# Windowed attention in a fused model: key and query products as four 64x64 tiles in one score bank pair, the exchange of the two images by DMA, and a new order in ScalarE's list

**Trace summary.** The page is one execution under the profiler, slowest core; times in us unless marked ns, Lnnn a source line. Parts: engine busy times, 40 slices in busy tenths (PEclk is TensorE's granted clock), DMA queues, the critical chain, the costliest instruction groups (busy, mean ns, idle before and its releaser), DMA issues. The chain is left out here.

```text
span 1931.7 us, 44396 instructions
## 1 busy us (share of the span) xinstructions
PE 1604.2 (83%) x15576; PEld 635.8 (33%) x15576; DVE 1357.3 (70%) x1933; ACT 1348.5 (70%) x2676; POOL 1303.1 (67%) x1474
## 2 busy tenths in 40 slices
PE   7699997969999889868777677777776587799999
PEld 2365653215566523312222222222221122233332
DVE  5588885138888632799999999999999624612111
ACT  6588887668888776866776667776665477555555
POOL 4776674066777431599999999999999613444443
PEclk9799998989999899876667776767765699899999
DMA  2000000000000000556665555666555000122221
GB/s 80 4 6 9 5 7 2 1 4 6 6 9 6 3 1 1 120 128 135 134 134 126 119 119 130 135 134 133 125 119 119 22 1 1 35 60 66 68 70 46
DMA packets 62381, 117.27 MB, mean 61 GB/s; under 512 B 19360, under 2 KB 39136, under 8 KB 61920
## 3 DMA queue, kind: packets, MB, share of 16 engines
q1 hardware_dynamic: 62176, 114.56, 26.0%
HBM read 97.30 MB, written 17.23 MB: 59 GB/s over the span
## 5 line engine op out<-in xcount | busy, mean ns | idle before, releaser
L1487 POOL TENSOR_TENSOR mb_hc<-mb_hst,mb_crep 128x396 f32<-128x396 f32 x512 | 516.2, 1027 | 39.6 <-DVE mb_hst L1443 34.8
L1443 DVE TENSOR_TENSOR_SCAN mb_hst<-mb_da,mb_carry,mb_dr 128x396 f32<-128x396 f32 x448 | 456.9, 1020 | 0.0
L1307 ACT ACTIVATE mb_da<-mb_rep,a_t 128x396 f32<-128x396 f32 x512 | 304.1, 618 | 150.4 <-DVE mb_hst L1443 143.2
L1429 DVE TENSOR_TENSOR mb_dr<-mb_rep,mb_brep 128x396 f32<-128x396 f32 x512 | 279.2, 545 | 5.6 <-issue 5.3
L1257 PE MATMUL mb_ysum<-mb_hc,pack_mamba 128*32 128x396 f32 x1024 | 163.5, 723 | 107.3 <-POOL mb_hc L1487 106.9
L499 POOL TENSOR_TENSOR at_km<-at_kf,pack_base 128x784 f32<-128x784 f32 x128 | 192.2, 1515 | 48.2 <-ACT at_kf L744 48.2
L1690 ACT ACTIVATE me_hid<-me_ps,pack_moe 128x396 f32<-128x396 f32 x256 | 137.2, 588 | 121.7 <-PE me_ps L1624 121.7
L1678 POOL TENSOR_TENSOR me_xm<-y,me_spread 128x396 f32<-128x396 f32 x128 | 119.9, 939 | 137.0 <-PE me_ps L1624 122.1
L1245 PE MATMUL mb_brep<-mb_bc,pack_mamba 32*128 32x396 f32 x256 | 159.0, 710 | 27.7 <-DVE mb_dr L1429 26.7
L240 POOL TENSOR_TENSOR cn_sq<-cn_xs 128x396 f32<-128x396 f32 x82 | 69.8, 853 | 164.3 <-DVE cn_xs L212 163.9
L771 ACT ACTIVATE at_pt<-at_tp 98x512 f32<-98x512 f32 x256 | 137.8, 590 | 26.8 <-PE at_tp L610 26.6
(11 more groups left out here) (217 smaller groups left out, 3233.3 us busy)
## 6 DMA issues: line engine op xcount, KB each, us to landing
mb_rep<-dt_rows SPq DMA_DIRECT2D x128, 396.0 KB, 6.6
mb_crep<-c_rows SPq DMA_DIRECT2D x128, 198.0 KB, 8.4
dt_rows<-mb_dtu SPq DMA_DIRECT2D x32, 396.0 KB, 2.4
me_spread<-pick_rows SPq DMA_DIRECT2D x30, 396.0 KB, 5.1
out_dram<-me_tok SPq DMA_DIRECT2D x32, 99.0 KB
tx_w<-txt_w_dram SPq DMA_DIRECT2D x12, 129.0 KB, 2.0
pack_swin<-swin_dram SPq DMA_DIRECT2D x2, 649.5 KB, 5.8
pack_mamba<-mamba_dram SPq DMA_DIRECT2D x1, 1040.5 KB, 8.4
```

What stands on the lines that cost most here:

```text
L1307: act.activation(da[:, g % DAB, :], rep[:, k % 2, w % 4, 0, :], ACT.Exp, scale=p["A"][:, w:w + 1]).then_inc(decay, 1)
L1429: dve.tensor_tensor(dr[g % DRB][:, :CH], rep[:, k % 2, w % 4, 1, :], brep[g4 % 2][:, :CH], ALU.mult).then_inc(driven, 1)
L1443: dve.tensor_tensor_scan(hst[:, g % HSB, :], da[:, g % DAB, :], dr[g % DRB][:, :CH], before, ALU.mult, ALU.add).then_inc(scanned, 1)
L1487: pool.tensor_tensor(hc[:, g % HCB, :], hst[:, g % HSB, :], crep[:, k % 2, w // 4, :], ALU.mult).then_inc(hc_done, 1)
```

**Old kernel.**

| what | value |
|---|---|
| median of 3 runs | 1929.51 us |
| the profiled execution: its own time, its span | 1933.52 us, 1931.7 us |
| PE, DVE, ACT, POOL busy, share of the span | 83%, 70%, 70%, 67% |
| first attention stage, first to last score product | about 77 to 302 us |
| second attention stage | about 431 to 658 us |
| DMA packets over the whole program | 62381, 117.27 MB |
| mean granted TensorE clock, share of full | 0.85 |

**Reference program.**

```python
xw = _window_partition(h)                      # windows of 49 tokens, 64 channels
qkv = (xw @ qkv_w.T + qkv_b).reshape(B_, N, 3, NH, HD).transpose(2, 0, 3, 1, 4)
q, k, v = qkv[0], qkv[1], qkv[2]
attn = einsum('bhnd,bhmd->bhnm', q * SCALE, k) + rel_pos_bias   # + mask when shifted
attn = softmax(attn, axis=-1)
o = einsum('bhnm,bhmd->bhnd', attn, v).transpose(0, 2, 1, 3).reshape(B_, N, C)
o = o @ proj_w.T + proj_b
```

**Patch.** The keys and queries of a row are made together by `kq_products`: four matmuls of 64x64 weights, one for each quadrant of the TensorE array, into the bank pair `scores[:, 1]` instead of `gp`. Keys and queries of image A and B must both leave on the partitions of their image, so a quadrant off the diagonal reads the other image's channels. The second twin of `xw` therefore no longer repeats its own image but holds the other one: GpSimd stages one twin, and two SBUF-to-SBUF DMAs a row (64 partitions x 8 windows x 49 floats each) write the other; for the first row of a stage VectorE copies it. The products stand in TensorE's list in the slot of the second quarter, ahead of the third quarter's scores. Both copies out stand in ScalarE's slot of the second quarter, with the exponential between them, and the exponentials stand ahead of the value and projection copies and the text steps. The first-quarter rule for the biased scores (written to `e` in SBUF, not back to PSUM) now holds for the second quarter too. The two memsets at the start of a stage move from GpSimd to VectorE.

```diff
...
+        def twin(half, j, t):
+            return xw[64 * half:64 * half + 64, j, :].rearrange("p (w t m) -> p w t m", w=NW, t=2)[:, :, t, :]
...
         def value_slots(j, half, odd):
...
         def value_rows(half, odd):
-            return scores[0:2 * WN, 0, half, :].rearrange("p (w h d) -> p w h d", w=NW, d=2 * HD)[:, :, :, odd * HD:odd * HD + HD]
+            return scores[0:2 * WN, 0, half ^ odd, :].rearrange("p (w h d) -> p w h d", w=NW, d=2 * HD)[:, :, :, odd * HD:odd * HD + HD]
...
                 def stage(k, j, c):
...
                     for part in window_parts(shifted, j, k):
-                        for twin in range(2):
-                            last = pool.tensor_copy(window_view(xw[:, j, :], part, twin), image_view(xn, j, part))
+                        last = pool.tensor_copy(window_view(xw[:, j, :], part, 0), image_view(xn, j, part))
                     last.then_inc(staged, 1)
...
-                pool.memset(qf[:, :, ROW:], 0.0).then_inc(zeroed, 1)
-                pool.memset(vb[:, :, :, :], 0.0).then_inc(zeroed, 1)
                 def prep(c):
                     stage(0, 0, 0)
+                    mask_heads(0, 0, 0)
                     stage(0, 1, 1)
-                    for q in range(4):
+                    for q in range(1, 4):
                         mask_heads(0, 0, q)
...
             @block.tensor
             def _(pe):
-                def one_of_twins(j):
-                    return xw[:, j, :].rearrange("p (w t m) -> p w t m", w=NW, t=2)[:, :, 0, :]
...
-                def k_product(j, c):
-                    pe.wait_ge(staged, CREDIT + BC + c + 1)
-                    if c in (1, 2):
-                        pe.wait_ge(q_out, CREDIT + BC + c)
-                    elif c > 2:
-                        pe.wait_ge(proj_out, CREDIT + BC + c - 2)
-                    pe.matmul(gp[:, :ROW], p["wk"], one_of_twins(j), start=True, stop=True).then_inc(k_mm, 1)
...
-                def q_product(j, c):
-                    pe.wait_ge(k_out, CREDIT + BC + c + 1)
-                    pe.matmul(gp[:, :ROW], p["wq"], one_of_twins(j), start=True, stop=True).then_inc(q_mm, 1)
+                def kq_products(j, c):
+                    if c == 0:
+                        pe.wait_ge(first_exchanged, blk + 1)
+                    else:
+                        pe.wait_ge(exchanged, 32 * ((NCH - 1) * blk + c))
+                        pe.wait_ge(biased, CREDIT + BQ + 4 * (c - 1) + 2)
+                    for half in range(2):
+                        rows, weights = slice(64 * half, 64 * half + 64), p["wq"] if half else p["wk"]
+                        for image in range(2):
+                            m = pe.matmul(scores[64 * image:64 * image + 64, 1, half, :ROW], weights[rows, rows],
+                                          twin(half, j, half ^ image), start=True, stop=True)
+                    m.then_inc(kq_mm, 1)
...
                     pe.wait_ge(k_masked, CREDIT + BQ + g + 1)
-                    if q == 2:
+                    if q >= 2:
                         pe.wait_ge(biased, CREDIT + BQ + g + 1 - 2)
...
                         pe.wait_ge(vt_out, CREDIT + 2 * (BC + c + 1))
+                    if q == 3 and not is_last(c):
+                        pe.wait_ge(k_out, CREDIT + BC + c + 2)
+                        pe.wait_ge(q_out, CREDIT + BC + c + 2)
                     for w in range(2):
...
                     if s == 1:
-                        pe.wait_ge(k_out, CREDIT + BC + c + 2)
+                        pe.wait_ge(proj_out, CREDIT + BC + c - 1)
                         pe.wait_ge(text.step, CREDIT + b + text.ADD)
...
                     if s == 2:
-                        pe.wait_ge(q_out, CREDIT + BC + c + 2)
                         pe.wait_ge(text.step, CREDIT + b + text.SQUARE)
...
                     if s == 5 and base is not None:
-                        pe.wait_ge(k_out, CREDIT + BC + c + 2)
+                        pe.wait_ge(proj_out, CREDIT + BC + c - 1)
                         pe.wait_ge(text.weights, 16 * (6 * blk + k))
...
                 def prep(c):
-                    pe.wait_ge(zeroed, CREDIT + 2 * (blk + 1))
-                    k_product(0, 0)
-                    q_product(0, 0)
+                    kq_products(0, 0)
+                    pe.wait_ge(zeroed, CREDIT + 2 * blk + 1)
                     score(0, 0, 0)
...
                         transposes(cb, qb)
-                    if q == 2 and ahead:
-                        text_read(k, 4 * j + 2)
-                        q_product(1 - j, c + 1)
                     if q == 3 and not is_first(c):
                         text_read(k, 4 * j + 3)
-                        projection(c - 1, c + 1 if ahead else None)
+                        projection(c - 1)
+                    if q == 1 and ahead:
+                        kq_products(1 - j, c + 1)
                     if q < 3:
...
                         values(jb, cb, qb)
-                    if q == 0 and ahead:
-                        k_product(1 - j, c + 1)
                     if q == 2:
...
                 def k_copy(j, c):
-                    act.wait_ge(k_mm, CREDIT + BC + c + 1)
+                    act.wait_ge(kq_mm, CREDIT + BC + c + 1)
                     act.wait_ge(k_masked, CREDIT + BQ + 4 * (c - 1))
-                    act.activation(kf[:, j, :], gp[:, :ROW], ACT.Identity, bias=p["bk"]).then_inc(k_out, 1)
+                    act.activation(kf[:, j, :], scores[:, 1, 0, :ROW], ACT.Identity, bias=p["bk"]).then_inc(k_out, 1)
...
                 def q_copies(j, c):
-                    act.wait_ge(q_mm, CREDIT + BC + c + 1)
+                    act.wait_ge(kq_mm, CREDIT + BC + c + 1)
                     act.wait_ge(s_mm, CREDIT + BQ + 4 * (c - 1))
-                    act.activation(qf[:, j, 0:ROW], gp[:, :ROW], ACT.Identity, scale=HD ** -0.5,
+                    act.activation(qf[:, j, 0:ROW], scores[:, 1, 1, :ROW], ACT.Identity, scale=HD ** -0.5,
                                    bias=p["bq_scaled"][:, :]).then_inc(q_out, 1)
...
                 def vt_copy(j, c):
...
                     act.wait_ge(vt_mm, CREDIT + BC + c + 1)
+                    act.wait_ge(zeroed, CREDIT + 2 * (blk + 1))
                     act.wait_ge(pv_mm, CREDIT + 8 * (BC + c - 1))
...
                 def prep(c):
-                    act.wait_ge(zeroed, CREDIT + 2 * (blk + 1))
                     k_copy(0, 0)
...
                         pt_copy(cb, qb, 1)
-                    if q == 2 and ahead:
+                    if q == 1 and ahead:
+                        k_copy(1 - j, c + 1)
+                    if not (is_first(c) and q == 0):
+                        exponential(*quarter_before(c, q))
+                    if q == 1 and ahead:
                         q_copies(1 - j, c + 1)
...
                         proj_copy(1 - j, c - 1)
-                    text_steps(k, 4 * j + q)
-                    if not (is_first(c) and q == 0):
-                        exponential(*quarter_before(c, q))
                     if q == 0:
                         vt_copy(j, c)
-                    if q == 0 and ahead:
-                        k_copy(1 - j, c + 1)
+                    text_steps(k, 4 * j + q)
                     if q == 0:
                         text_affine(k, 4 * j)
-                    if q == 1:
+                    if q == 2:
                         text_from_bank(k, 4 * j + 1)
...
             @block.vector
             def _(dve):
                 def with_bias(q):
-                    return e[:, q] if q == 0 else scores[:, q % 2, :, :NH * WN]
+                    return e[:, q] if q < 2 else scores[:, q % 2, :, :NH * WN]
...
                     dve.wait_ge(s_mm, CREDIT + BQ + g + 1)
-                    if q == 0:
+                    if q < 2:
                         dve.wait_ge(t_mm, CREDIT + BQ + g + 1 - 4)
...
                 def centre(c, q):
...
                     dve.wait_ge(maxed, CREDIT + BQ + g + 1)
-                    if q > 0:
+                    if q >= 2:
                         dve.wait_ge(t_mm, CREDIT + BQ + g + 1 - 4)
...
-                schedule(lambda c: None, slot, finish, dve)
+                def prep(c):
+                    dve.memset(qf[:, :, ROW:], 0.0).then_inc(zeroed, 1)
+                    dve.wait_ge(staged, CREDIT + BC + 1)
+                    for half in range(2):
+                        m = dve.tensor_copy(twin(half, 0, 1), twin(1 - half, 0, 0))
+                    m.then_inc(first_exchanged, 1)
+                    dve.memset(vb[:, :, :, :], 0.0).then_inc(zeroed, 1)
...
+                schedule(prep, slot, finish, dve)
...
             @block.sync
             def _(sp):
-                for layer in range(6 * blk, 6 * blk + 6):
+                def exchange(c):
+                    sp.wait_ge(staged, CREDIT + BC + c + 1)
+                    for half in range(2):
+                        sp.dma_start(twin(half, c % 2, 1), twin(1 - half, c % 2, 0)).then_inc(exchanged, 16)
```

(21 more changed lines are left out.)

**Forecast.** TensorE was taken to set the pace in the attention stages, VectorE and ScalarE close behind. Row savings of 21 us plus 7 us at stage starts made 28 us, so 1929.5 - 28 = about 1902 us, range 1888 to 1921.

**Effect.** The kernel now needs 1.1% more time.

The changed kernel takes 1952.86 us, the median of 4 runs (1945.20 to 1958.89), against 1931.3 us for the kernel before in the same comparison. The ratio is 1.0106, with a 95% interval of 1.0089 to 1.0122: it is slower by about 21 us (the two medians differ by 21.6 us), where I had forecast 28 us less.

The account below looks back on a forecast made before the run.

Parts of the forecast that it names:

- A row drops the two products for keys and queries: TensorE, each attention row: key and query products of 0.87 us each give way to four score-form tiles of 0.82 us.
- Of the 0.92 us, 0.65 are gained in each of 32 rows: Attention rows: TensorE loses 1.74 us and gains 0.82, 0.92 less; only 0.65 us counted per row, 21 us in all.
- three engines above 90%: Attention stages: TensorE, VectorE and ScalarE taken as this busy, so only 0.65 of 0.92 us a row was counted.
- The start of each stage gives 3.5 us: Stage start: GpSimd's 3.51 us memset no longer ahead of staging, both products at once; 3.5 us a stage, 7 in all.
- The strongest way to a slower kernel is the exchange by DMA: Each row: 1024 added packets need about 8 us; TensorE waiting 2 us in 30 rows gives 1962 us; slower: chance 0.07.
- the program's mean of 0.129 us a packet: DMA exchange: the whole program's mean packet time, used to put a row's 1024 packets on 16 engines at about 8 us.

**Why the prediction was wrong.**

The prediction said 1902 us (1888 to 1921), faster by 28 us; the kernel took 1952.9 us, slower by about 21 us.

Each of the two attention stages has 16 rows of windows of about 14 us, each of four quarters. The steps of a small text layer are woven in between: in 12 of the 32 rows VectorE also runs a recurrence over a text layer (the scan), and 12 others, each just ahead of one of these, have a text layer's second half.

The main cause of the slower time is a collision of VectorE and GpSimd. In each of the 12 rows with the scan, GpSimd's two key masks (the keys multiplied by a mask for each head) begin 0.15 to 0.68 us ahead of VectorE's subtraction of the second quarter, which since the change reads its scores from SBUF. The subtraction takes 1.68 to 2.20 us instead of 0.97, the division behind it comes 1.2 us later (ninth row), and TensorE stands idle 1.7 to 2.4 us a row for it (12.1 us in the first stage and 10.3 us in the second, none before). With one added wait, which holds the masks back until the subtraction is done, the kernel took 1931.5 us, 21.4 us less, and these 12 rows fell from 199.4 to 177.1 us. Every one of these subtractions, wherever it began, ended 2.34 to 2.36 us after the first mask's start: about one mask of 1.5 us and one subtraction of 0.97 us, one behind the other. The Trainium skill, SBUF — State Buffer, section "SBUF: two separate sides", has this as an exclusive lock on a port pair that VectorE and GpSimd share: whichever instruction starts first has it to its end, among VectorE's those in a 2-port perf mode or with two SBUF inputs (the latter only against a GpSimd instruction that reads SBUF). The trace agrees in all three cases: reading PSUM, the subtraction kept 0.97 us beside the masks; reading SBUF and first, it kept 0.97 us and the two masks took 3.64 us instead of 2.99; reading SBUF and second, it took 2.18 us.

The move of the scores to SBUF is not enough alone. Made by itself in the kernel before, it gave 1931.3 us, no change: the subtraction began first in 11 of the 12 rows and kept its time. In the one row where it began 0.09 us behind the masks it took 2.25 us, again ended 2.34 us after the first mask's start, and the row took 0.9 us more.

Part of the loss is TensorE's clock. In four of the six rows with the scan of the first stage the granted clock fell from 2.4 to 1.2 GHz for a part of the row, behind an idle stretch of TensorE of 1.96 to 2.4 us; these took 16.9 to 18.4 us, the two without the fall, with idle stretches of 1.86 and 1.95 us, 15.4 and 15.5 us. Their mean of 17.5 less 15.4 is 2.1 us, four times about 8 us; one row in the second stage gave about 1.5 us more. With the wait added, the six rows took 14.2 to 14.3 us and their clock stayed up.

Point by point:

- *A row drops the two products for keys and queries, 1.74 us of TensorE, and gets four 64x64 tiles for 0.82 us.* Right, and the four tiles were even cheaper: 0.72 us.
- *Of the 0.92 us, 0.65 are gained in each of 32 rows, 21 us.* This is the step that failed. The rows without the second half or the scan (the second and third of each stage) gained 0.4 to 0.7 us each, as forecast. The 12 with the second half gained nothing (175.1 us before and after), and the 12 with the scan lost 28.4 us. I had put the limit on the gain at "three engines above 90%", but the busy times of the first stage before are 98% for TensorE, 88% for VectorE and 85% for ScalarE; and I had taken the durations and starts of their operations as fixed. They weren't: the subtraction took twice its time once its scores were in SBUF and GpSimd's masks had begun, and a step moved in ScalarE's list delayed what waits on it.
- *The 12 rows with the second half of a text layer.* Their gain was there and was given back at once by ScalarE's order. The exponential of the text's normalization stood behind the copies of the value products, so GpSimd's scaling, which reads it, and then ScalarE's next text step and all its copies waited. With that one step put back ahead the kernel took 1939.6 us, 13.2 us less, and these 12 rows fell from 14.6 to about 13.5 us: 1.1 us under the kernel before, more than forecast.
- *The start of each stage gives 3.5 us.* Right in size: the first row's value products came 4.3 us earlier, those of the second stage 4.9 us earlier than the first stage's end would have them, and the first row of each stage gave 1.2 to 1.3 us of that back (its granted clock was 0.68 and 0.70 instead of 0.94 and 0.95); net 3.0 and 3.7 us. Which of the memset, the exchange on VectorE and the joined products gave it was not tried.
- *The strongest way to a slower kernel is the exchange by DMA, about 8 us for the two transfers of a row.* It wasn't that way. A transfer landed in 2.6 us at the median, and with the exchange left out from each stage's fourth row on the kernel took 1954.4 us, no less. The 8 us rested on the program's mean of 0.129 us a packet, at 1.8 KB a packet; the 31,680 packets that were added, of 196 bytes for the most part, took about 0.02 us each, an estimate from the DMA shares before and after ((0.276 x 1952.5 - 0.26 x 1931.7) x 16 / 31,680).

With both, the added wait and the one ScalarE step put back, the kernel took 1920.0 us, 0.9933 of the kernel before: 12 us faster than it, and still 18 us above the forecast. Most of that lies in the rows with the scan: 178.8 us against 171.0 before, where 0.65 us less a row would be 163.2 us. Of the 7.8 us above the kernel before, 6.0 us are in the second stage, where TensorE waits up to 1.5 us a row for a sum of GpSimd for the text (7.1 us in all, none before). That looks like a third cost, which neither repair touches; no run tried it. Open too is why the subtraction now begins behind the masks: with all text steps of ScalarE put back ahead it still did, and the kernel took 1944.8 us.

**What to carry to other kernels.**

Before an operand is moved from PSUM to SBUF, look on the timeline for what GpSimd does at that moment: two operations that each fit alone may run one behind the other, and here a start 0.2 us earlier or later decided which engine pays. Where the engine that pays is the one that TensorE waits for, a wait on the other engine can pay: here one added wait gave 21.4 us. And read a repeating row class by class: a saving of 0.4 to 0.7 us was real in the plain rows, given back in one class and outweighed in another, which no mean over the stage showed.

**What the runs showed of the hardware.**

- Four fp32 64x64 products of 392 columns, one a quadrant of the array, take 0.72 us together (the score products of the same form 0.82 us), where one 128x128 product of 392 columns takes 0.87 us.
- A subtraction of 784 columns on VectorE, fp32 with both inputs in SBUF, that began 0.15 to 0.68 us after a GpSimd mask of 1.5 us ended 2.34 to 2.36 us after the mask's start, in 12 of 12 rows.
- A scan of 128 columns on VectorE took 1.26 us before and 1.72 us after; in both it ended about 0.3 us behind a GpSimd mask that had begun ahead of it. As the scans of 396 columns in the Mamba block took 1.02 us, it was probably held up in the kernel before too.
- Idle stretches of TensorE of 1.96, 1.96, 1.97 and 2.42 us in the first stage of the changed kernel were each followed by half clock for a part of the next 9 to 10 us (0.61 granted in the 8.7 us of the ninth row), those of 1.86 and 1.95 us by none; in the second stage, of six stretches of 1.71 or 1.72 us one was. With the added wait, 0.74 us in the same place was followed by none in that row.
- 60 transfers between SBUF partitions, each 98 KB in pieces of 196 bytes, landed in 2.5 to 4.3 us, 2.6 us at the median; with 52 of them left out the kernel took 1954.4 us against 1952.9 us.
